# A two-layer transformer kernel: next layer's norm by batches, one closing block, an eight-bank table and a fuller first stage

### Which function is being tuned?

```python
def layer(x, c, wmod, attention, ffn):
    sa, ca, ga, sb, cb, gb = split6(silu(c) @ wmod)          # (2, 1, 512) each
    ga = (2 * (ga >= 0) - 1) * maximum(abs(ga), 0.25)        # and the same for gb
    x = x + ga * attention(layernorm(x) * (1 + ca) + sa)
    return x + gb * ffn(layernorm(x) * (1 + cb) + sb)
# layer 0 attention: 32 heads of 128, 8 key heads, rotary, causal softmax, wo
# layer 0 ffn: 16 experts, top 2 of 4 groups, and a shared expert
# layer 1 attention: 32 heads of 16, rotary, causal softmax, wo
# layer 1 ffn: x @ W.T + b, plus 8 low-rank adapters (rank 16),
#              weighted by softmax over e of (q_e . k_e) / sqrt(32)
```

### Which lines change?

Gates are spread by a DMA that reads the stored row into all partitions. The weights of layer 0 attention begin to load in the first block, and two of them are split there. At the end of the experts block, the sum and norm of the first batch go between the gathered adds, with their transposes and scale; the projections follow in the order of batches, high passes first. Layer 1 attention has a table of banks for each kind of tile, all eight in it, and another order, two fours ahead. It also takes the high part of the output weights. The output projection and the feed-forward are one block, whose norm is by batches.

```diff
 class GateRows:
-    def pe(self, pe):
-        for m, (n, b) in enumerate(self.pieces):
-            ...
-            pe.matmul(self.banks[m % 2][:, :], self.g.pick[0:B, b, :], self.gate[0:B, self.whichs[n], :],
-                      start=True, stop=True).then_inc(self.rows, 1)
+    def load(self, queue):
+        for n, which in enumerate(self.whichs):
+            queue.dma_start(self.out[:, n, :, :], self.src[:, which, :].partition_broadcast(P)).then_inc(self.rows_in, 16)
...
+class FirstWeights:
+    RAW, SPLIT = 4, 2
+    def load(self, sync):
+        for c in range(self.RAW):
+            sync.dma_start(self.raw[:, c, :], self.srcs[c]).then_inc(self.raw_in[c], 16)
+        sync.dma_start(self.table[:, :, :], self.rope).then_inc(self.table_in, 16)
...
 # first block
                 norm.load(sync, range(TT, NT))
+                begun.load(sync)
                 for n in range(2, 6):
                     for k in range(KT):
                         mod.load(sync, n, k)
                 sync.wait_ge(mod.chain, 7)
-                sync.dma_start(a["gate0"], gate[0:B, :, :]).then_inc(stored, 16)
-                sync.wait_ge(stored, 16)
+                sync.dma_start(a["gate0"], gate).then_inc(g.stored, 16)
...
 # experts, VectorE, after the last expert
             mod.dve_gates(dve, g.gate1)
             mod.dve_columns(dve, 1)
-            for t in range(2, NT):
+            add(2)
+            add(3)
+            ...
+            norm.dve_sum(dve, 0)
+            for t in range(TT):
+                dve.wait_ge(norm.summed, t + 1)
+                norm.dve_stat(dve, t)
+            norm.dve_variance(dve, link, 0)
+            add(4)
+            norm.dve_normal(dve, link, 0)
+            for t in range(TT + 1, NT):
                 add(t)
...
 # projections
-        pieces = [(t, c) for c in range(3) for t in range(NT)]
+        pieces = [(b * TT + u, c) for c, b in ((0, 0), (1, 0), (0, 1), (1, 1), (2, 0), (2, 1)) for u in range(TT)]
...
             chunks.pool(pool, range(KT))
-            pool.wait_ge(norm.normed, NT)
-            pad(g.q1, slice(0, NT), 0.0)
             pool.wait_ge(s_["padded"], 1)
-            for n in range(NT):
+            for n in range(2 * NT):
+                if n == TT:
+                    pool.wait_ge(chunks.split, 2 * KT)
+                    pad(g.k1, slice(0, TT), 1.0)
+                ...
                 rotate(n)
                 if n < KT:
                     chunks.pool(pool, (KT + n,))
+                if n >= 3 * TT:
+                    chunks.pool(pool, (2 * KT + n - 3 * TT,))
...
+            pe.wait_ge(norm.split_lo, KT)
+            for n in range(TT):
+                high_passes(n)
+            for n in range(TT):
+                low_pass(n)
             for n, (t, c) in enumerate(pieces):
+                if n < TT:
+                    continue
+                if n == TT + 1:
+                    norm.pe(pe, (1,))
...
 # layer 1 attention
-        RING, out_bank = 7, g.bank[7]
-        SEQUENCE = (("S", 1, 0), ("M", 0, 0), ("T", 0, 0), ("S", 1, 1), ("T", 0, 1), ("BACK", -1, 0), ("Q", 2, 0),
-                    ("K", 2, 0), ("S", 1, 2), ("T", 0, 2))
+        BANKS = {("S", 0): (7, 3, 4, 6), ("S", 1): (7, 0, 1, 3), ("S", 2): (5, 7, 6, 4),
+                 ("T", 0): (2, 4, 6, 5), ("T", 1): (1, 2, 0, 3), ("T", 2): (3, 1, 5, 0),
+                 ("M", 0): (5,), ("BACK", 0): (7,), ("Q", 0): (1,), ("K", 0): (0,), ("V", 0): (2,)}
+        SEQUENCE = (("S", 2, 0), ("K", 3, 0), ("M", 1, 0), ("S", 2, 1), ("T", 1, 0), ("BACK", -1, 0), ("T", 1, 1),
+                    ("S", 2, 2), ("Q", 4, 0), ("V", 0, 0), ("T", 1, 2))
...
 # the end
-        rows = layer1_output(nc, ctx, g, a["l1_chunks"])
-        layer1_experts(nc, g, rows, a["l1_chunks"], a["lora_a"], a["lora_b"], a["l1_bias"], out)
+        layer1_rest(nc, g, o_chunks, o_high, a["gate1"], a["l1_chunks"], a["lora_a"], a["lora_b"], a["l1_bias"], out)
...
 # its TensorE
-            norm.pe(pe)
+            for t in range(2, NT):
+                if t + 2 < NT:
+                    turn(t + 2)
+                if t == NT - 2:
+                    norm.pe(pe, (0,))
+                project(t)
             query_keys(0)
             down_and_whole(0)
             for t in range(NT):
...
+                if t == 0:
+                    norm.pe(pe, (1,), range(KT - 1))
+                if t == 1:
+                    norm.pe(pe, (1,), (KT - 1,))
```

More of the change, by code:

```diff
@@ L233, in __init__ @@
         self.hf = sb("hf", [P, KT, B * T]) if hf is None else hf
+        self.parts = [self.hf[:, 0:KT, b * T:(b + 1) * T] for b in range(B)] if hf is not g.y else None
         self.stats = sb("stats", [P, NT, 6])
@@ L274, in dve_stats @@
                     dve.wait_ge(self.x_in[t], 16)
[L275 to L281, removed]
+                self.dve_stat(dve, t)
+            self.dve_variance(dve, link, b)
             if split and b == 1:
                 self.dve_split(dve, (0,))
[L284 to L293, removed]
+            self.dve_normal(dve, link, b)
     def dve_split(self, dve, batches=range(B)):
@@ L307, in act_root, with act_affine @@
         act.activation(self.std[:, h], self.var[:, h], ACT.Sqrt).then_inc(self.std_ready, 1)
+    def act_affine(self, act, b, split=True):
+        g, split = self.g, self.split and split
+        for k in range(KT):
+            act.wait_ge(self.turned, b * KT + k + 1)
+            act.activation(self.parts[b][:, k, :], g.bank[self.banks[b][k]][:, :], ACT.Identity,
+                           scale=g.mod[:, self.scale, k * B + b:k * B + b + 1],
+                           bias=g.mod[:, self.shift, k * B + b:k * B + b + 1]).then_inc(self.affine, 1)
+            if split and k:
+                self.act_hi(act, b * KT + k - 1)
+        if split:
+            self.act_hi(act, b * KT + KT - 1)
     def act(self, act, roots_first=False):
-        g = self.g
+        self.act_root(act, 0)
         if roots_first:
-            for b in range(B):
-                self.act_root(act, b)
+            self.act_root(act, 1)
         if self.mod_ready is not None:
@@ L316, in act, with pe @@
         for b in range(B):
-            if not roots_first:
+            if b and not roots_first:
                 self.act_root(act, b)
[L319 to L329, removed]
+            self.act_affine(act, b)
+    def pe(self, pe, batches=range(B), ks=range(KT)):
         g = self.g
+        fills = [bank for own in self.banks for bank in own]
         for b in batches:
             pe.wait_ge(self.normed, (b + 1) * TT)
-            for k in range(KT):
-                if b:
-                    pe.wait_ge(self.affine, k + 1)
+            for k in ks:
+                bank = self.banks[b][k]
+                before = [n for n in range(b * KT + k) if fills[n] == bank]
+                if before:
+                    pe.wait_ge(self.affine, before[-1] + 1)
                 for t in range(TT):
-                    mm = pe.transpose(g.bank[k][:, t * P:(t + 1) * P],
+                    mm = pe.transpose(g.bank[bank][:, t * P:(t + 1) * P],
                                       self.xn[:, b * TT + t, k * P:(k + 1) * P], g.ident[:, :])
@@ L471, in layer0_attention @@
         weights = weight_order(first, rest)
+        assert tuple(w for _, w in weights[:RAW]) == begun.ORDER
         MM = ("PROJ", "V", "OUT")
@@ L517, in with_weights @@
         def with_weights(pieces):
-            items = [(at, 1, part, op) for at, part, op in pieces] + [(at, 0, "split", w) for at, w in weights]
+            items = [(at, 1, part, op) for at, part, op in pieces] + [(at, 0, "split", w) for at, w in weights[begun.SPLIT:]]
             return [x[2:] for x in sorted(items, key=lambda x: x[:2])]
@@ L1223, in _ @@
             take_y(STEPS0 - 1)
+            norm.act_root(act, 0)
+            act.wait_ge(mod.chain, 2)
+            act.wait_ge(norm.turned, KT)
+            norm.act_affine(act, 0, split=False)
         @block.vector
@@ L1293, in __init__, with load_one @@
         self.hi_done, self.split = g.sem(f"{name}_hi_done"), g.sem(f"{name}_split")
+    def load_one(self, sync, n):
+        if n >= self.ring:
+            sync.wait_ge(self.split, n - self.ring + 1)
+        sync.dma_start(self.raw[n % self.ring], self.items[n][0]).then_inc(self.raw_in[n % self.ring], 16)
     def load(self, sync):
[L1296 to L1299, removed]
+        for n in range(len(self.items)):
+            self.load_one(sync, n)
     def act(self, act, ns):
@@ L1310, in pool, with layer1_projections @@
             pool.tensor_tensor(lo, self.raw[n % self.ring], hi.bitcast(F32), ALU.subtract).then_inc(self.split, 1)
-def layer1_projections(nc, g, weights, rope1):
+def layer1_projections(nc, g, norm, gate_dram, weights, rope1):
     with ExitStack() as ctx:
@@ L1339, in _ @@
         def _(sync):
+            for k in range(KT):
+                chunks.load_one(sync, k)
+            norm.gate.load(sync)
+            for n in range(KT, 3 * KT):
```

(231 more changed lines are left out.)

496 lines of the change are left out of this document (232 added, 264 removed).

### What did one profiled run look like?

One profiled execution on the slowest core, in us unless ns is written; L12 is line 12 of the kernel. 1 busy time (PEld: TensorE's weight loads), 2 busy tenths in 40 slices (PEclk: granted clock), 3 DMA queues, 4 the chain that ended last, 5 costly groups with the idle time before them and its releaser, 6 DMA issues. The chain is left out here.

```text
span 1610.8 us, 22459 instructions
## 1 busy us (share of the span) xinstructions
PE 1359.8 (84%) x7516; PEld 1009.5 (63%) x7516; DVE 876.7 (54%) x2379; ACT 793.9 (49%) x1794; POOL 496.7 (31%) x488
## 2 busy tenths in 40 slices
PE   3799999999999999999975999995199777777588
PEld 1578788887888778887763736662177333333466
DVE  5566666666666666676655521113733655553444
ACT  3376766767667666676662312321241555554131
POOL 0652532534334343342300041124182111112340
PEclk9899999999999999999998799998599999998889
DMA  6210100101001010034003645544200000000201
GB/s 214 87 53 14 46 14 8 53 14 47 14 8 53 14 47 14 14 118 139 1 1 132 257 150 173 180 135 153 98 1 1 2 1 1 1 1 27 72 7 46
DMA packets 51955, 97.03 MB, mean 60 GB/s; under 512 B 7261, under 2 KB 15725, under 8 KB 51843
## 3 DMA queue, kind: packets, MB, share of 16 engines
q1 hardware_dynamic: 46003, 78.76, 14.7%
q0 software_dynamic: 5120, 16.78, 2.9%
q10 hardware_dynamic: 720, 0.06, 0.0%
HBM read 72.51 MB, written 23.08 MB: 59 GB/s over the span
## 5 line engine op out<-in xcount | busy, mean ns | idle before, releaser
L551 POOL TENSOR_TENSOR a_turned<-a_by_cos,a_by_sin 128x512 f32<-128x512 f32 x80 | 102.9, 1286 | 407.3 <-DVE a_by_sin L733 407.3
L691 ACT ACTIVATE a_probs<-a_probs,a_negmax 128x128 f32<-128x128 f32 (+3 forms) x256 | 143.1, 559 | 124.4 <-DVE a_negmax L750 123.1
L1645 DVE CUSTOM_DVE_ANT_0 banks<-banks,shade 128x128 f32<-128x128 f32 (+3 forms) x256 | 117.2, 527 | 86.0 <-PE banks L1525 86.0
L750 DVE CUSTOM_DVE_ANT_0 a_probs<-banks,shade 128x128 f32<-128x128 f32 (+3 forms) x256 | 124.6, 487 | 71.3 <-PE banks L101 67.9
L699 ACT ACTIVATE a_probs<-a_probs,a_rsum 128x128 f32<-128x128 f32 (+3 forms) x256 | 140.8, 550 | 0.0
L766 DVE TENSOR_TENSOR a_pt_lo<-banks,a_pt_hi 128x512 fp32r<-128x512 f32 x160 | 105.3, 682 | 35.0 <-ACT a_pt_hi L706 34.5
L1593 ACT ACTIVATE a_probs<-banks 128x512 f32<-128x512 f32 (+1 forms) x192 | 85.5, 532 | 73.7 <-PE banks L1536 73.7
L733 DVE TENSOR_TENSOR a_by_sin<-a_plain,a_table 64x512 f32<-64x512 f32 x160 | 119.1, 745 | 2.2
L99 PE MATMUL banks<-a_wo_hi,a_o_hi 128*128 128x512 f32 x256 | 106.8, 417 | 15.0 <-issue 15.0
L557 POOL TENSOR_TENSOR a_qk_lo<-a_turned,a_qk_hi 128x512 fp32r<-128x512 f32 x80 | 105.4, 1321 | 25.1 <-ACT a_qk_hi L676 25.1
L760 DVE RECIPROCAL a_rsum<-a_rowsum 128x1 f32<-128x1 f32 x256 | 42.0, 164 | 121.2 <-ACT a_probs L691 118.0
(11 more groups left out here) (316 smaller groups left out, 3361.5 us busy)
## 6 DMA issues: line engine op xcount, KB each, us to landing
a_raw<-in_chunks SPq DMA_DIRECT2D x72, 256.0 KB, 2.7
rows_in<-a_nought SPq DMA_DIRECT2D x64, 128.0 KB, 1.9
w<-in_w SPq DMA_DIRECT2D x16, 512.0 KB, 8.3
xs<-rows_in SPq DMA_DIRECT2D x32, 256.0 KB, 2.6
rows_out<-e_prod POOLq DMA_DIRECT2D x32, 256.0 KB, 2.7
wmod_first<-in_wmod SPq DMA_DIRECT2D x24, 256.0 KB, 7.0
w<-in_w SPq DMA_DIRECT2D x16, 256.0 KB, 9.4
k<-in_l_chunks SPq DMA_DIRECT2D x16, 256.0 KB, 5.0
```

Source lines behind the costliest of these rows:

```text
L551: pool.tensor_tensor(turned[:, n % 2, :], by_cos[:, :], by_sin[:, :], ALU.add).then_inc(s_["roped"], 1)
L691: act.activation(p_, p_, ACT.Exp, scale=-1.0, bias=negmax[:, n % ring:n % ring + 1], accum_out=rowsum[:, n % ring:n % ring + 1]).then_inc( ...
L750: dve.tensor_tensor_reduce(out=probs[:, unit % 2, h, 0:w], in0=score_banks[n % 3][:, 0:w], in1=g.shade[:, TT * P - w:], scale=-1.0, scalar ...
L1645: dve.tensor_tensor_reduce(out=unmasked, in0=unmasked, in1=g.shade[:, TT * P - w:], scale=-1.0, scalar=-NEG, op0=ALU.add, op1=ALU.min, acc ...
```

### How long did it take before?

| | us |
|---|---|
| median of 3 runs (lowest, highest) | 1615.0 (1613.07, 1621.01) |
| the profiled execution, its own time | 1612.5 |
| its span in the profile | 1610.8 |
| TensorE busy | 1359.8 (84%) |
| VectorE, ScalarE, GpSimd busy | 876.7, 793.9, 496.7 |
| first matmul of layer 0 attention starts at | 46.07 |
| last matmul before the gathered adds, start | 1112.0 |
| first projection matmul of layer 1, start | 1172.21 |
| first and last transposes of layer 1 attention | 1242.18, 1473.49 |
| first matmul of its output projection | 1485.45 |
| first matmul of the closing feed-forward | 1543.36 |

### Did it help?

The edit saved 3.4% of the run time.

The changed kernel takes 1561.1 us (median of 4 runs, 1558.4 to 1563.9) against 1614.4 us (the kernel before, with a fourth run): a ratio of 0.9662 with a 95% interval of 0.9631 to 0.9694. The profiled execution took 1558.4 us, its span is 1556.7 us.

| stretch | before, us | after, us | difference | forecast |
|---|---|---|---|---|
| to the first matmul of layer 0 attention | 46.1 | 41.0 | -5.0 | -6 |
| to the last expert product (starts at 1103.11 and 1099.90) | 1057.0 | 1058.9 | +1.8 | -1 |
| to the first transposes of layer 1 attention | 139.1 | 142.1 | +3.1 | -3 |
| layer 1 attention, to the next block's first transposes | 233.5 | 199.6 | -33.9 | -18 |
| to the end | 135.1 | 115.0 | -20.1 | -24 |

A forecast was written before the change was run, and what follows sets the result against it. TensorE was taken to bound the run inside its blocks, and seams where it idles the rest; in layer 1 attention no engine is full. 24 + 18 + 7 + 3 = 52 us off 1615.0 gave 1563 us, range 1535 to 1590.

The forecast's parts named there:

- the projections: Projections before layer 1 attention: may begin near 1150 instead of 1172.21 us, but only 3 us gained after waits.
- Layer 1 attention: Layer 1 attention, held for 232 us by its order and the emptying of banks: deeper lookahead takes 18 us off.
- the closing block: Output projection to feed-forward: first batch's norm beside the last projections, 29 and 3 us off, 8 back, 24 off.
- the start with the gates: First attention matmul some 6 us earlier by loading weights in the first block, gates by DMA 1: 7 us off.
- the gain per four: Layer 1 attention: deeper lookahead cuts a four from about 14 to 12.8 us.
- the 8: Experts block, before the projections: the norm placed in it lengthens it by 8 us.
- this giving back: Projections: TensorE waits some 11 us behind the second weight, another 6 behind the third; experts block 8 us longer.
- the gap between the last addition and the feed-forward's first matmul: From 1511.86 to 1543.36 us: 29 us off with the first batch's norm beside the last projections.
- an earlier output projection: Output projection before the feed-forward: an earlier projection gives 3 us more.
- 8 us back: Output projection and feed-forward: 8 us lost to the second batch's transposes and waits on single banks.
- Spreading the gates by DMA: Gates spread to all partitions by DMA: gives 1 us.
- The other side: Layer 1 attention: fixed banks delay fills, 58 us added against 34 gained elsewhere, 1639 us; slower given 0.03.

### Why was the prediction right in its total and wrong in the sizes of its terms?

The forecast was 1563 us, 52 us off; 53 us were measured. The main cause is the new order and bank table of layer 1 attention: with this block alone put back, the kernel took 1594.0 instead of 1561.1 us, 33 of the 53 us. That the total came out is luck. One term was 16 us too small, and three others, the projections, the closing block and the start with the gates, were 6, 4 and 4 us too large.

**Layer 1 attention: right cause, size too small.** It was argued that no engine was full there (TensorE busy 22.3 of 30 us), that order and bank releases held it, and that a four of heads would fall from about 14 to 12.8 us, 18 us in all. The block lost 33.9 us, from 233.5 to 199.6. The mis-sized step is the gain per four: in the middle of the block a four went from 14.13 to 11.57 us, 2.6 us less where 1.2 were forecast. That makes 28 us over the first eleven of the fifteen intervals; the last four, where the work runs out, were 14 us shorter, and the head, 39.5 us instead of 31.4 to the first finished four, gave 8 back. The forecast had no term for head and end.

The runs also showed what in it does the work. All numbers are for the whole kernel and for a four in the middle of the block:

| order | banks | kernel, us | a four, us | head, us |
|---|---|---|---|---|
| old | seven in rotation, values apart | 1594.0 | 14.12 | 31.4 |
| old | table, values apart | 1594.2 | 13.48 | 39.7 |
| old | eight in rotation | 1622.0 | 16.0 | 35.0 |
| new | seven in rotation, values apart | 1589.5 | 13.50 | 47.0 |
| new | table of seven, values apart | 1591.5 | 13.08 | 53.2 |
| new | table of eight, values' bank shared | 1561.1 | 11.57 | 39.5 |

Order or table alone takes 0.6 us off a four, and both with the values' bank apart 1.0 us; only the order two fours ahead together with a table in which the values' bank is used by others takes off 2.6. In the three kernels between that shorten a four, a longer head takes this back in part or in whole. Some of that is work begun earlier; some may be TensorE's clock, granted at 0.50 to 0.53 of full speed from 1250 to 1270 us for the new order with rotation and the old order with a table, at 0.59 with the table of seven, at 0.86 in the changed kernel and at 1.00 with everything old. The share of each was not separated. Not tried were the new order with eight banks in rotation and the old order with a table that shares the values' bank, so it stays open how much of the 30 us between the last two rows is the eighth bank and how much the choice of who follows whom.

**The projections: the waits seen, the sum of the wrong sign.** The forecast was an early start of about 22 us, of which 11 would go behind the second weight and 6 behind the third, with the experts block 8 us longer by the norm, and 3 us gained. These terms don't add up to 3: they make 5 us gained if the 8 is already in the 22, and 3 us lost if it is not. TensorE started even earlier, 27.7 us on the clock and 24.5 against the last expert product, and the stretch up to attention still became 3.1 us longer, so 27.6 us were given back. The mis-sized step is this giving back: the waits were 14.09 and 5.14 us, 19 where the forecast had 17, and two things were not counted. The seam's second batch now has its transposes among the projections (1.9 us from 1177.58). And TensorE comes out of each wait at the lower of its clock levels: from 1215.61 to 1221.3 a matmul of 512 columns takes 0.63 us instead of 0.39 and they follow each other after 0.43 us instead of 0.23, and from 1210 to 1242 us the granted clock is 0.89 of full speed where the kernel before had 1.00. Some 35 matmuls of the projections run so, against four before, which is an estimate of 6 us. Together these are 27 of the 27.6 us.

With the second weight split ahead of all rotations the whole took 1553.9 us, 7.3 less, and the first wait was 7.45 us. So the wait was for the split, as argued. What remained was VectorE's release of the banks, which had come 2 to 3 us after the beginning of the wait in the changed kernel and came 7 us after it here.

The Trainium skill, "SBUF — State Buffer", section "Who interferes with whom", says that a VectorE instruction with two inputs in SBUF contends with a GpSimd instruction that reads SBUF. The trace agrees: with the split moved beside them, VectorE's eight 128x512 additions and multiplications for the second batch took 10.0 us instead of 5.1, which accounts for 4.9 of the 7.45 us that stayed.

**The closing block: 24 us forecast, 20.1 measured.** This block was read from the two traces alone; no run put it back. The forecast was 29 us off the gap between the last addition and the feed-forward's first matmul, 3 us for an earlier output projection, and 8 us back. The gap of 31.5 us is gone, but the projections that now hold the first batch's norm take 34.3 us to the feed-forward's first matmul where they took 26.4 to the last addition: TensorE waits 2.80 us in them for the norm and spends 3.3 us on its transposes. So this term was 23.7 us and not 29. The output projection began 0.9 us sooner and not 3 (8.8 us after the block's first transposes instead of 9.8). The gate's row by DMA, issued behind four weight transfers, lands late, and VectorE waits 8.91 us for it before any of its work, of which the first three instructions don't need it. Moving that wait behind them was not tried. After the feed-forward's first matmul, where the second batch's norm now lies, the run takes 71.9 us instead of 67.4: 4.5 back, where the forecast had 8.

**The start and the gates: 7 us forecast, 3.2 measured.** With weights loaded in the first block, the first attention matmul starts 5.0 us earlier, where 6 were forecast. Spreading the gates by DMA, counted at 1 us, brought nothing at the second norm: from the last matmul of layer 0 attention to the next transposes there were 17.4 us before and are 18.3 now. Layer 0 attention itself takes 1.0 us longer, for a reason that was not looked for.

**The other side** was a four of 17.6 us instead of 14 under fixed banks. It didn't happen with the table of the changed kernel. The eight rotating banks under the old order came nearest to it, 16.0 us and 1622.0 us in all, slightly more than the kernel before (a ratio of 1.003). So a bank choice can turn the sign of the whole change.

### What carries over to other kernels?

Ask of each PSUM fill which tile was in its bank before and how much TensorE work lies between, and look at a tile that is open for only half of the time but keeps a bank to itself: here sharing that bank, with a table made for it, took a four from 13.1 to 11.6 us. Time a software pipeline in its middle; a mean over all of it also moves when work is only begun earlier, and the head then pays for it. An earlier start on TensorE is worth what its next wait is not: follow the second and third input of the work that starts early, and price each stop with its slow restart. When parts of a change meet in one total, check the total by stretches, since it can be right through errors that cancel.

### What did the runs show of the hardware?

A VectorE instruction of almost no size can take as long as a GpSimd instruction beside it. The timeline of the changed kernel in the closing block (start, length):

```profile
1469.40 1.29 POOL L1867 TENSOR_TENSOR x<-x,q 128x512 f32<-128x512 f32 x1 [0.94 <-DVE q L2039]
...
1469.44 1.27 DVE L272 TENSOR_TENSOR n_fix<-n_rstd 128x4 f32<-128x4 f32 x1
...
1470.65 1.28 POOL L1378 TENSOR_TENSOR l_w_lo<-k,l_w_hi 128x512 fp32r<-128x512 f32 x1
1470.75 1.21 DVE L273 TENSOR_TENSOR n_fix<-n_fix,n_var 128x4 f32<-128x4 f32 x1
...
1472.20 0.16 DVE L275 TENSOR_TENSOR n_rstd<-n_rstd,n_fix 128x4 f32<-128x4 f32 x1
```

Two multiplications of 128x4, each begun just after a GpSimd TENSOR_TENSOR, end with it after 1.27 and 1.21 us; a third, with GpSimd quiet, takes 0.16. That is 2.2 us more on the chain of the norm, which TensorE then waited for (2.80 us ahead of its transposes at 1474.36). The Trainium skill, "SBUF — State Buffer", section "Who interferes with whom", calls the shared ports an exclusive lock, and these rows agree: the later instruction ends with the earlier one.
